# A graph kernel's edge loop: VectorE's copy of the sums behind the first one-hots, one-hots of the second half's destinations behind the sixth group

## The diff under test

VectorE's program order in a tile changes in two places. The copy of the sums (`finish`) is issued after the one-hots of group 0 and ahead of `node_first`; it stood behind the one-hots of group 1 and the first half of dst_oh. The second half of dst_oh is issued behind the one-hots of group 5; it stood behind those of group 4 (`h = gi // 4` is 1 for both). Nothing else is changed.

```diff
--- before.py
+++ after.py
@@ -809,7 +809,7 @@
                                               place_g[:, :, :].unsqueeze(1).to_broadcast([P, G // 2, P, 2]),
                                               lane_2.unsqueeze(2).to_broadcast([P, G // 2, P, 2]),
                                               ALU.is_equal).then_inc(oh_ready, 1)
-                            if gi in (1, 4):
+                            if gi in (1, 5):
                                 h = gi // 4
                                 dve.wait_ge(rel_ready, 2 * b + h + 1)
                                 late(dve, attr_done[h], b)
@@ -819,10 +819,10 @@
                                                   .to_broadcast([P, CPT * CK, CD]), ALU.is_equal).then_inc(dst_ready, 1)
                             if isinstance(b, int) and b == 1 and gi == 0:
                                 turn_weights()
+                        if node and gi == 0:
+                            finish(b - 2, par)
                         if attend and gi == 0:
                             node_first(b - 3)
-                        if node and gi == 1:
-                            finish(b - 2, par)
                         if attend and gi == 2:
                             node_second(b - 3)
                         if attend and gi == 5:
```

## What the kernel has to compute

```python
h = relu(layernorm(x))
aggr = segment_sum(h[src] + edge_attr_96, dst)            # layer 0
x = x + h*(1 + eps) + relu(aggr @ W1 + b1) @ W2 + b2
h = relu(layernorm(x))
q, k, v = h[src] @ qW, h[dst] @ kW, h[dst] @ vW           # layer 1, 4 heads of 24
e = exp(clip(sum(q * k), -10, 10))
x = x + h + segment_sum(e / (segment_sum(e, src)[src] + 1e-8) * v, src)
```

## Baseline

| what | value |
|---|---|
| time, median of 3 runs | 3002.05 us (3001.08 to 3005.8) |
| the profiled execution: its own time | 3000.49 us |
| the profiled execution: span | 2998.7 us |
| busy over the span: PE, DVE, ACT, POOL | 74%, 91%, 75%, 54% |
| mean granted TensorE clock | 0.989 |
| VectorE's copy of the sums, in the loop | 549 ns each |
| dst_oh, in the loop | 816 ns each |

### Profiler output for the unedited kernel

The page is one execution under the profiler, slowest core; times in us unless marked ns, Lnnn a source line. Parts: engine busy times, 40 slices in busy tenths (PEclk is TensorE's granted clock), DMA queues, the critical chain, the costliest instruction groups (busy, mean ns, idle before and its releaser), DMA issues. The chain is left out here.

```text
span 2998.7 us, 73314 instructions
## 1 busy us (share of the span) xinstructions
PE 2221.8 (74%) x23141; PEld 1052.9 (35%) x23141; DVE 2725.4 (91%) x3788; ACT 2255.9 (75%) x3445; POOL 1608.4 (54%) x941
## 2 busy tenths in 40 slices
PE   4599999999999866666666666666666666666666
PEld 3477777777777611111111111111111111111111
DVE  7788888888888689999999999999999999999998
ACT  2376666666666578888888888888788888888887
POOL 3311111111111157777777777777777777777776
PEclk9999999999999989999999999999999999999999
DMA  6588888888888633333333333333333323333332
GB/s 197 165 298 287 287 287 286 287 287 287 286 287 287 229 94 86 86 88 88 87 86 87 89 88 86 87 89 87 86 87 89 88 83 89 86 87 89 86 88 54
DMA packets 318188, 449.81 MB, mean 150 GB/s; under 512 B 118239, under 2 KB 279591, under 8 KB 317953
## 3 DMA queue, kind: packets, MB, share of 16 engines
q1 hardware_dynamic: 251364, 278.54, 33.7%
q10 hardware_dynamic: 65789, 166.79, 14.1%
q0 software_dynamic: 800, 1.64, 0.2%
HBM read 268.78 MB, written 178.07 MB: 149 GB/s over the span
## 5 line engine op out<-in xcount | busy, mean ns | idle before, releaser
L1319 POOL TENSOR_TENSOR wa<-wa,counts 128x968 f32<-128x968 f32 (+1 forms) x637 | 1424.8, 2237 | 497.0 <-ACT wa L1299 497.0
L1233 PE MATMUL sca<-qb,kb 32*128 32x484 f32 (+1 forms) x2548 | 695.0, 622 | 614.6 <-DVE wa L1367 596.5
L1336 DVE SCALAR_TENSOR_TENSOR wb<-scb,counts 128x968 f32<-128x968 f32 (+1 forms) x637 | 740.5, 1162 | 55.0 <-issue 4.0
L1367 DVE TENSOR_SCALAR wa<-sca 128x968 f32<-128x968 f32 (+1 forms) x637 | 733.3, 1151 | 0.0
L1295 ACT ACTIVATE scb<-scb 128x968 f32<-128x968 f32 (+1 forms) x637 | 611.1, 959 | 152.9 <-DVE scb L1362 152.8
L1233 PE MATMUL scb<-qb,kb 32*128 32x484 f32 (+1 forms) x2548 | 695.0, 622 | 0.0
L1299 ACT ACTIVATE wa<-wa 128x968 f32<-128x968 f32 (+1 forms) x637 | 642.1, 1008 | 25.9
L1246 PE MATMUL acc<-wb,vb 128*32 128x484 f32 (+1 forms) x2548 | 645.8, 586 | 2.5 <-POOL wa L1319 2.5
L1246 PE MATMUL acc<-wa,vb 128*32 128x484 f32 (+1 forms) x2548 | 645.8, 585 | 0.0
L1233 PEld LDWEIGHTS sca<-qb,kb 32*128 32x128 f32 x2548 | 192.6, 184 | 1161.3 <-DVE wa L1367 1127.4
L977 ACT ACTIVATE slab<-grp 128x392 f16<-128x392 f32 x784 | 378.6, 497 | 268.3 <-PE grp L1081 262.1
(11 more groups left out here) (159 smaller groups left out, 2010.0 us busy)
## 6 DMA issues: line engine op xcount, KB each, us to landing
count_d<-rowsT ACTq DMA_DIRECT2D x294, 512.0 KB, 3.6
counts<-count_d SPq DMA_DIRECT2D x588, 242.0 KB, 2.6
attr_w<-in_edge_attr SPq DMA_DIRECT2D x392, 240.0 KB, 3.7
counts<-count_d SPq DMA_DIRECT2D x49, 232.0 KB, 2.5
keys_d<-srct SPq DMA_DIRECT2D x1, 3437.5 KB
keys_d<-srct ACTq DMA_DIRECT2D x1, 3437.5 KB
dst_w<-dstf_d SPq DMA_DIRECT2D x196, 5.0 KB, 4.1
count_d<-rowsT ACTq DMA_DIRECT2D x49, 64.0 KB, 1.6
```

What stands on the lines that cost most here:

```text
L1233: last = pe.matmul(bank, kb[32 * q:32 * q + 32, t * P:(t + 1) * P], qb[32 * q:32 * q + 32, par, 0:wd], start=True, stop=True)
L1319: pool.tensor_tensor(wa[:, r, :, 0:wd], wa[:, r, :, 0:wd], cnt[:, t % C, 0:wd].unsqueeze(1).to_broadcast([P, 2, wd]), ALU.mult).then_inc(w ...
L1336: dve.scalar_tensor_tensor(out=wb[:, ring(t), :, 0:wd], in0=scb[:, (par + t) % 2, :, 0:wd], scalar=REST_LO, in1=cnt[:, t % C, 0:wd].unsque ...
L1367: dve.tensor_scalar(wa[:, r, :, 0:wd], sca[:, :, 0:wd], CLIP, -CLIP, ALU.min, ALU.max).then_inc(clip_a, 1)
```

## A guess before measuring

The prediction took TensorE to bound the edge loop; 0.59 (copy) + 0.1 (adds) - 0.15 (third group) = 0.54 us a tile, times 46 tiles, 25 us, gave 3002 + 25 = 3027 us, 8 in 10 within 3013 to 3038.

## On the chip

The edit cost 1.3% of the run time.

The kernel became slower: 3042.37 us (3040.18 to 3043.87) against 3001.67 us, ratio 1.0133 with a 95% interval of 1.0121 to 1.0145, so 40.7 us more. The profiled execution took 3043.16 us with a span of 3041.1 us, 42.4 us more than before.

What follows compares the result with a forecast made beforehand.

Steps and rivals of the forecast that it cites:

- TensorE bounds the loop and waits once a tile for the second group's one-hots: Edge loop: TensorE busy 183 of 200 us, VectorE 172; TensorE idles 0.88 us a tile until the second group's lane_oh.
- the copy itself delays the norm by 0.59 us: VectorE's chain to the second one-hots: the copy ahead starts x at 611.97 instead of 611.38, TensorE 0.59 us later too.
- GpSimd's adds, now beside the norm, cost 0.1 us: GpSimd's three adds follow the copy and run beside the norm and second one-hots: 0.1 us more a tile.
- 0.15 us come back at the third group: Third group's lane_oh comes about as early as before while TensorE is later: 0.15 us a tile given back.
- 0.54 us a tile: Sum for one edge-loop tile: 0.59 + 0.1 - 0.15 = 0.54 us slower.
- the sum stops there: Whole kernel: 0.54 us a tile times 46 tiles that have all stages, 25 us, so 3002 + 25 = 3027 us.
- the second half of dst_oh, the destinations' one-hots, moves for free: VectorE behind the sixth group: dst_oh, 0.82 us long, slides into 1.07 us of idling before kb, at no cost.
- the strongest way to a faster kernel: Groups from the third on come earlier, TensorE's small waits vanish: 0.1 us a tile gained, 2997 us; faster by over 0.2% 0.05.

## Looking back

### Why the prediction had the direction right and the size too small

The change made the kernel 40.7 us slower, 3042.4 us; the forecast was slower, 3027 us with a range up to 3038 us. The main cause is the move of VectorE's copy of the sums to the head of the chain copy, layer norm, second group's one-hots, for which TensorE waits in every tile of the edge loop: with this move alone the kernel took 3040.8 us against 3003.7 us of before on the same chip. Of the 42.4 us between the profiled executions 26 us are tiles that are 0.56 us longer, 8.8 us are stretches of slow clock in six tiles, and some 7 us lie outside the loop's body. The forecast had the first of these (25 us); the step that failed is that it put nothing for the clock, and nothing for what lies outside the loop.

- That TensorE bounds the loop and waits once a tile for the second group's one-hots, so that whatever is put ahead of them counts in full: right. The wait grew from 0.88 us to 1.78 and 1.62 us by turns. A tile of before was read as 18.73 us; by its own two copies (615.10 and 633.81) it is 18.71 us, which changes nothing in the sum.
- That the copy itself delays the norm by 0.59 us: right in size. The norm's first operation (x) started 0.60 us behind the start of the last MLP matmuls before and 1.16 us after, 0.56 us later; in every other tile 1.08 us, 0.47 us later.
- That GpSimd's adds, now beside the norm, cost 0.1 us: the mechanism was right, the size was off about three times. Two of the norm's operations were stretched, cen from 0.27 to 0.42 us and sq from 0.26 to 0.48 us in one tile (on average 0.37 and 0.48), together with the steps between 0.34 us, and 0.27 us in every other tile. With the adds held back behind the second one-hots both were at 0.27 and 0.26 us again, and the time fell from 3040.8 (copy alone, same chip) to 3019.0 us.
- That 0.15 us come back at the third group, since TensorE had waited there from the end of its last matmul (616.90) to 617.05: too little, 0.31 us came back. That end is modelled and was a poor measure of the wait; the starts tell it. Before, the third group's matmuls started 0.37 us behind the start of the matmul ahead of them (616.68 to 617.05); after the change it was 0.06 us (617.73 to 617.79), so the whole wait, 0.31 us, was gone. VectorE's one-hots of that group were not as early as before: counted from the last MLP matmuls they ended at 6.14 us before and at 6.37 us after, which was still ahead of TensorE.
- So 0.54 us a tile was near the measured 0.56 us, but by luck, as two errors nearly cancel: the adds cost 0.2 us more than forecast and the third group gave back 0.16 us more. 46 tiles make 26 us, against 25 us forecast.
- That the sum stops there, with 46 equal tiles at an unchanged clock and nothing outside them: this is the step that failed. In the profiled execution six tiles were 1.46 us longer, 8.8 us in all, with a granted clock of 0.50 (the level of 1.2 GHz) for a while behind TensorE's long wait. Before there was no such stretch in the loop's body. With eight extra matmuls in the wait the clock stayed at 1.00 there, the long tiles went away and the kernel took 3033.0 us, 7.8 us less than with the copy alone on the same chip. Without these stretches the time would have lain in the forecast range, which ended at 3038 us. The Trainium skill, "TensorE: Matmul & The Clock Gate", section "What's actually happening", says that the throttled clock is the default and that activity releases it; the run with work put into the wait agrees with that.
- That the second half of dst_oh, the destinations' one-hots, moves for free: right. Alone it gave 3003.7 us against 3003.7 us, ratio 1.0000 (0.9991 to 1.0010).
- That, as the strongest way to a faster kernel, TensorE's small waits behind the second group might give back more than that group loses: they did not; all that came back is the 0.31 us at the third group, and the rest of the tile was 0.05 us longer.

Some 7 us of the 42.4 us between the two profiled spans lie outside the loop's body. The first copy of vb (the v rows for the attention; the last of them ends the edge loop) is 3.2 us later than before; in the four kernels of the experiments it was 0.7 to 2.5 us later, the one that moved only dst_oh among them (1.7 us), so no link to the copy is seen. From the last vb copy to the end it took 1946.5 us before and 1947.0 us with dst_oh alone, but 1949.6 to 1950.7 us in the four kernels with the early copy. The code there is the same, and each has one profile. Up to the last softmax weights that VectorE makes, the granted clock stood at 0.50 for 24 us of that time before and with dst_oh alone, and for 27 to 34 us in the four kernels with the early copy, so a part of the difference may be the clock's; no run tests it. Why the attention takes 3 to 4 us more behind an early copy stays open.

For the stretched operations the Trainium skill, "SBUF — State Buffer", section "Who interferes with whom", says that a VectorE operation with two SBUF inputs contends with a GpSimd operation that reads SBUF, that one in a two-port mode contends with GpSimd, and that a reduction (tensor_reduce) on trn2 never does. The trace agrees for the first and the last: sq has two SBUF inputs and went from 0.26 to 0.48 us, while the reduction to mean, beside the first of the adds, stayed at 0.25 us. cen, from SBUF to SBUF, went from 0.27 to 0.42 us; in which mode it ran no run shows.

### What to carry to other kernels

An early operation on an engine that is not the bottleneck is dear if the bottleneck engine waits for the end of the chain that it joins: find that wait first, and put the operation behind what ends it, as the kernel before did. Ask what the moved operation releases as well: here the adds on GpSimd that it triggers stretch the same chain by 0.27 to 0.34 us, and holding them back won 22 us of the 37, the clock's share included. And where a wait of TensorE grows, look at the granted clock tile by tile, since a mean of 0.99 over the loop hid six tiles that were 1.5 us longer than the rest.

### What the runs showed of the hardware that was not expected

- The same kind of wait came with a fall of the clock in some kernels and in others not. Per tile TensorE waited at the same place 0.88 us before, 1.35 and 1.42 us by turns with the adds held, 1.62 and 1.78 us with the full change or the copy alone, and 0.75 and 0.91 us behind the extra matmuls. Long tiles came only with the 1.62 and 1.78 us, in six of the 46 tiles with the full change and in five with the copy alone, behind waits of either length. Why in these tiles and not in the others stays open.
- The extra matmuls cost nothing and gave 7.8 us: TensorE was busy for 771.42 instead of 734.75 us of 830 us, and the kernel was faster.
- Contention between VectorE and GpSimd moved with the adds. Beside the norm GpSimd's three adds took 0.39 us each and VectorE's operations were stretched; beside the one-hots the first took 0.91 us and lane_oh 0.87 instead of 0.69 us, so both sides paid there.
